# Graph attention on edges: sender and receiver rows summed on TensorE while they are turned, with another order on ScalarE

### What does this kernel compute?

```python
s_proj = jnp.einsum('nf,fhd->nhd', x, Ws) + bs
r_proj = jnp.einsum('nf,fhd->nhd', x, Wr) + br
se = s_proj[senders]
re = r_proj[receivers]
logits = jnp.einsum('ehd,d->eh', mish(se + re), aw) + ab[0]   # mish(x) = x * tanh(softplus(x)), 4 heads of 16
lmax = jax.ops.segment_max(logits, receivers, num_segments=n)
ex = jnp.exp(logits - lmax[receivers])
denom = jax.ops.segment_sum(ex, receivers, num_segments=n)
alpha = ex / denom[receivers]
out = jax.ops.segment_sum(alpha[..., None] * se, receivers, num_segments=n)
...
x = _layernorm(x + out, axis=-1)
```

### Which lines change?

The sums of sender and receiver rows are no longer made on VectorE. TensorE makes them in PSUM, already turned, with an identity as the moving side: one matmul of a pair of gathered columns and two matmuls of receiver columns (64 features each, accumulated in the same place), seven times a group, in two alternating PSUM buffers `zT`. ScalarE's first pass and VectorE's first multiplication read `zT`; the second multiplication writes `mT`, so the seven transposes and ScalarE's copy are gone. The activation passes work on 128 x 896 values as before. ScalarE's round has another order: deviation, rows, weights and squares of older groups first, then the activation of group i.

```diff
--- before.py
+++ after.py
@@ -2064,7 +2064,7 @@
             s_rl = [own(f"gat_recv{k}") for k in range(3)]
             s_so, s_ro = own("gat_sums_out"), own("gat_rows_out")
             s_scat, s_aw, s_prep, s_fill, s_fin = sem("gat_scattered"), own("gat_aw"), own("gat_prep"), own("gat_fill"), own("gat_fill_in")
-            s_z, s_w, s_mish, s_turned, s_copied, s_logit = (own(f"gat_{k}") for k in ("z", "w", "mish", "turned", "copied", "logit"))
+            s_z, s_w, s_mish, s_logit = (own(f"gat_{k}") for k in ("z", "w", "mish", "logit"))
             s_nb, s_rows = own("gat_nbig"), own("gat_turned_sums")
             s_dm, s_f, s_msg, s_sum, s_cen, s_sq, s_var, s_sd, s_res = (own(f"gat_{k}") for k in ("dm", "f", "msg", "sum", "cen", "sq", "var", "sd", "res"))
             s_bc, s_bt, s_sb, s_bs = own("gat_carry"), own("gat_carried"), sem("gat_rim"), own("gat_sums_in")
@@ -2073,8 +2073,7 @@
                 gx = sb("gx", [P, NB, GW, D], F32, c1)
                 rr = sb("rr", [P, 3, D, GW + 1], F32, c1)
                 zsw = sb("zsw", [P, 3, GW, D], F32, c1)
-                zz, sg, ww = (zsw[:, k, :, :] for k in range(3))
-                mi = sb("mi", [P, GW, D], F32, c1)
+                mi, sg, ww = (zsw[:, k, :, :].rearrange("p t d -> p (t d)") for k in range(3))
                 mT = sb("mT", [P, HALVES * P], F32, c1)
                 cr, ct, fB = (mT[:, k * 2 * P:(k + 1) * 2 * P].rearrange("p (q w) -> p q w", q=2) for k in range(3))
                 ms = sb("ms", [P, C, GW + 1], F32, c1)
@@ -2099,7 +2098,7 @@
                 c20 = sb("c20", [P, 1], F32, c1)
                 sB = sb("sB", [P, CW], F32, c1)
                 m68 = sb("m68", [P, 5, C], F32, c1)
-                tp = ps("tp", [P, 1024], c1)
+                zT = ps("zT", [P, 2, 1024], c1)
                 lp = ps("lp", [P, 512], c1)
                 cps = ps("cps", [P, 2, 512], c1)
 
@@ -2181,19 +2180,34 @@
                         pe.wait_ge(s_bc, 2)
                         nc.tensor.transpose(cps[:, 0, 0:D], ct[0:D, 0, :], ident[0:D, 0:D]).then_inc(s_bt, 1)
                         pe.wait_ge(s_aw, 2 * H * 16)
-                        for g in range(NW):
+
+                        def turned_sums(g):
+                            pe.wait_ge(s_gr[g % NB], (g // NB + 1) * GW * 16)
+                            if g >= 3:
+                                pe.wait_ge(s_rl[g % 3], (g // 3) * 16)
+                            if g >= 2:
+                                pe.wait_ge(s_mish, g - 1)
+                            for q in range(HALVES):
+                                z = zT[:, g % 2, q * P:(q + 1) * P]
+                                nc.tensor.matmul(z, gx[:, g % NB, 2 * q:2 * q + 2, :].rearrange("p t d -> p (t d)"), ident[:, :], start=True, stop=False)
+                                for k in range(2):
+                                    last = nc.tensor.matmul(zT[k * D:(k + 1) * D, g % 2, q * P:(q + 1) * P], rr[:, g % 3, :, 2 * q + k], ident[:, :], start=False, stop=True)
+                            last.then_inc(s_z, 1)
+
+                        def logits(g):
                             pe.wait_ge(s_mish, g + 1)
-                            if g:
-                                pe.wait_ge(s_copied, g)
-                            for q in range(HALVES):
-                                last = nc.tensor.transpose(tp[:, q * P:(q + 1) * P], mi[:, 2 * q:2 * q + 2, :].rearrange("p t d -> p (t d)"), ident[:, :])
-                            last.then_inc(s_turned, 1)
-                            pe.wait_ge(s_copied, g + 1)
                             if g:
                                 pe.wait_ge(s_dm, g)
                             for q in range(HALVES):
                                 last = nc.tensor.matmul(lp[:, q * 2 * H:(q + 1) * 2 * H], mT[:, q * P:(q + 1) * P], aw8[:, :], start=True, stop=True)
                             last.then_inc(s_logit, 1)
+
+                        pe.wait_ge(s_fill, NW + 1)
+                        for i in range(NW + 1):
+                            if i >= 1:
+                                logits(i - 1)
+                            if i < NW:
+                                turned_sums(i)
                         pe.wait_ge(s_bc, 3)
                         for q in range(2):
                             last = nc.tensor.transpose(cps[0:C, q, 0:P], m68[:, q, :], ident[:, :])
@@ -2219,7 +2233,7 @@
                             act.wait_ge(s_z, g + 1)
                             if g:
                                 act.wait_ge(s_mish, g)
-                            A.activation(ww, zz, ACT.Relu, bias=c20[:, 0:1], scale=-1.0)
+                            A.activation(ww, zT[:, g % 2, 0:HALVES * P], ACT.Relu, bias=c20[:, 0:1], scale=-1.0)
                             act.drain()
                             A.activation(ww, ww, ACT.Exp, bias=c20[:, 0:1], scale=-1.0)
                             act.drain()
@@ -2230,12 +2244,6 @@
                             A.activation(ww, sg, ACT.Ln, bias=ones[:, 0:1], scale=1.0)
                             act.drain()
                             A.activation(ww, ww, ACT.Exp, scale=-1.0).then_inc(s_w, 1)
-
-                        def turned(g):
-                            act.wait_ge(s_turned, g + 1)
-                            if g:
-                                act.wait_ge(s_logit, g)
-                            A.activation(mT[:, :], tp[:, 0:HALVES * P], ACT.Copy).then_inc(s_copied, 1)
 
                         def limits(g):
                             A.activation(nbt[:, :, :], nbigf[:, g, :].unsqueeze(1).broadcast_to([P, H, GW + 1]), ACT.Copy).then_inc(s_nb, 1)
@@ -2273,20 +2281,17 @@
                         for n in range(NW):
                             fill_in(n)
                         for i in range(NW + 3):
-                            if i < NW:
-                                mish_squares(i)
                             if i >= 3:
                                 deviation(i - 3, GW)
-                            if 0 <= i - 1 < NW:
-                                turned(i - 1)
                             if 0 <= i - 2 < NW:
                                 rows(i - 2)
                             if 0 <= i - 1 < NW:
                                 weights(i - 1)
-                            if i < NW:
-                                mish_inverse(i)
                             if 0 <= i - 2 < NW:
                                 squares(i - 2, GW)
+                            if i < NW:
+                                mish_squares(i)
+                                mish_inverse(i)
                         act.wait_ge(s_dm, NW + 1)
                         A.activation(fB[0:C, :, :], fB[0:C, :, :], ACT.Exp).then_inc(s_f, 1)
                         act.wait_ge(s_dm, NW + 2)
@@ -2339,19 +2344,13 @@
                         dve.drain()
                         dve.sem_inc(s_fill, 1)
 
-                        def messages_in(g):
-                            dve.wait_ge(s_gr[g % NB], (g // NB + 1) * GW * 16)
-                            if g >= 3:
-                                dve.wait_ge(s_rl[g % 3], (g // 3) * 16)
-                            V.tensor_tensor(zz, gx[:, g % NB, :, :], rr[:, g % 3, :, 0:GW].rearrange("p d t -> p t d"), ALU.add).then_inc(s_z, 1)
-
                         def mish(g):
                             dve.wait_ge(s_w, g + 1)
+                            V.scalar_tensor_tensor(mi, sg, 1.0, zT[:, g % 2, 0:HALVES * P], ALU.subtract, ALU.mult)
                             if g:
-                                dve.wait_ge(s_turned, g)
-                            V.scalar_tensor_tensor(mi[:, :, :], sg, 1.0, zz, ALU.subtract, ALU.mult)
-                            dve.drain()
-                            V.tensor_tensor(mi[:, :, :], mi[:, :, :], ww, ALU.mult).then_inc(s_mish, 1)
+                                dve.wait_ge(s_logit, g)
+                            dve.drain()
+                            V.tensor_tensor(mT[:, :], mi, ww, ALU.mult).then_inc(s_mish, 1)
 
                         def maxima(g):
                             a, b = mx[:, g % 2, :, :], mx[:, (g + 1) % 2, :, :]
@@ -2399,8 +2398,6 @@
                         for i in range(NW + 3):
                             if 0 <= i - 1 < NW:
                                 mish(i - 1)
-                            if i < NW:
-                                messages_in(i)
                             if i >= 3:
                                 variance(i - 3, GW)
                             if 0 <= i - 2 < NW:
```

### Where does the old version spend its time?

How to read it: one execution, slowest core, us unless ns; L and a number is a source line. 1 busy time by engine, 2 the same in 40 slices (tenths; PEclk the granted TensorE clock), 3 DMA queues, 4 the chain that set the end, 5 groups by cost and what they waited for, 6 DMA issues and landing times. The chain is left out here.

```text
span 5653.2 us, 54108 instructions
## 1 busy us (share of the span) xinstructions
PE 2726.1 (48%) x11690; PEld 1882.5 (33%) x11690; DVE 3816.3 (68%) x8353; ACT 2387.8 (42%) x5828; POOL 3740.2 (66%) x3545
## 2 busy tenths in 40 slices
PE   1778699997999222327777355512222122220000
PEld 1445455554666122225555344412121111110000
DVE  6999888886777445444444688867777677775554
ACT  2888544444666144431111222255454355551000
POOL 1777577766777177756665666657887476645776
PEclk9888789997999566655555555555555555555555
DMA  1444212222232754422222333363343344442222
GB/s 55 141 142 141 85 55 69 70 65 66 95 99 91 270 143 100 97 72 69 67 68 63 93 113 112 113 212 102 104 115 98 105 145 141 136 129 75 74 74 72
DMA packets 494907, 584.21 MB, mean 103 GB/s; under 512 B 296734, under 2 KB 384189, under 8 KB 487504
## 3 DMA queue, kind: packets, MB, share of 16 engines
q1 hardware_dynamic: 381536, 477.76, 25.8%
q0 software_dynamic: 113136, 103.92, 9.1%
HBM read 257.99 MB, written 323.46 MB: 103 GB/s over the span
## 5 line engine op out<-in xcount | busy, mean ns | idle before, releaser
L1691 POOL DMA_INDIRECT gx<-rows,idx x784 | 764.6, 975 | 381.9 <-issue 221.4
L2173 POOL DMA_INDIRECT gx<-rows,meta x392 | 517.3, 1320 | 129.5 <-issue 118.9
L845 PE MATMUL pa<-hj,hp 128*128 128x392 f32 x1568 | 571.9, 519 | 37.5 <-DVE hj L1085 37.3
L2555 POOL DMA_INDIRECT gx<-rows,meta x392 | 413.6, 1055 | 201.5 <-issue 109.7
L832 POOL DMA_INDIRECT gv<-tab_m,meta x392 | 437.0, 1115 | 161.5 <-issue 119.2
L1408 POOL DMA_INDIRECT xo<-x_rows,meta x392 | 399.4, 1019 | 192.8 <-issue 119.2
L530 POOL DMA_INDIRECT xg<-in_x_dram,meta x392 | 398.6, 1017 | 139.5 <-issue 110.4
L832 POOL DMA_INDIRECT gv<-tab_s,meta x392 | 411.3, 1049 | 119.7 <-issue 119.7
L2773 POOL DMA_INDIRECT gx<-rows,idx x392 | 390.1, 995 | 136.7 <-issue 124.8
L2566 PE MATMUL bnp<-hq,meta 128*1 128x128 f32 x784 | 173.2, 413 | 499.1 <-ACT hq L2614 499.1
L845 PEld LDWEIGHTS pa<-hj,hp 128*128 128x128 f32 x1568 | 313.1, 204 | 263.2 <-DVE hj L1085 52.2
(11 more groups left out here) (534 smaller groups left out, 8293.9 us busy)
## 6 DMA issues: line engine op xcount, KB each, us to landing
sums<-acc SPq DMA_DIRECT2D x49, 1024.0 KB
rows<-o SPq DMA_DIRECT2D x168, 224.0 KB, 2.1
srow<-srcT_d SPq DMA_DIRECT2D x56, 448.0 KB, 4.4
erow<-encT_d SPq DMA_DIRECT2D x56, 448.0 KB, 5.3
rows<-o SPq DMA_DIRECT2D x56, 448.0 KB, 3.2
sums<-acc SPq DMA_DIRECT2D x112, 224.0 KB, 1.9
rows<-res SPq DMA_DIRECT2D x112, 224.0 KB, 2.3
rows<-X SPq DMA_DIRECT2D x56, 448.0 KB, 4.4
```

The lines of the kernel that those rows point to most:

```text
L845: last = nc.tensor.matmul(pa[:, 0:T], hp[:, g % 2, t, :], hj[:, g % 2, t, :], start=False, stop=False)
L1691: pool.indirect_dma_start(out=gx[:, k, q, t, :], out_offset=None, in_=d, in_offset=bass.IndirectOffsetOnAxis(ap=idx[:, k, q, t:t + 1], axi ...
L2173: pool.indirect_dma_start(out=gx[:, g % NB, t, :], out_offset=None, in_=T3s, in_offset=bass.IndirectOffsetOnAxis(ap=meta[:, j, SROW:SROW + ...
L2555: pool.indirect_dma_start(out=gx[:, c % NB, t, :], out_offset=None, in_=T4, in_offset=bass.IndirectOffsetOnAxis(ap=meta[:, c * GW + t, SRO ...
```

### How long did it take before?

| | before |
|---|---|
| median of 3 runs | 5651.65 us (5649.41 to 5655.57) |
| the profiled execution | 5655.13 us, span 5653.2 us |
| TensorE matmul busy | 2726.1 us (48%) |
| VectorE busy | 3816.3 us (68%) |
| ScalarE busy | 2387.8 us (42%) |
| GpSimd busy | 3740.2 us (66%) |
| attention loop, 540 us of it (3840 to 4380) | VectorE 400.8, ScalarE 267.8, GpSimd 424.9, TensorE 124.9 us busy, granted clock 0.50 |

### Faster or slower?

Run time went up by 0.55%.

| | before | changed |
|---|---|---|
| median of 5 runs | 5651.65 us (5647.36 to 5656.64) | 5682.75 us (5676.56 to 5690.42) |
| ratio | | 1.0055, 95% interval 1.004 to 1.007 |
| the profiled execution | 5655.13 us, span 5653.2 | 5690.42 us, span 5688.6 |
| TensorE / VectorE / ScalarE / GpSimd busy in 460 us of the loop (3900 to 4360) | 104.9 / 339.5 / 225.1 / 369.8 us | 264.1 / 294.5 / 205.1 / 332.5 us |
| granted clock there | 0.50 | 0.50 |

A forecast was written before the change was run, and what follows sets the result against it. A ring of ScalarE and VectorE was taken to bound the loop: first activation 8.4 us later, then 589.7 us against 563.9, so 34 us later at group 27, tail unchanged; forecast 5685 us, range 5668 to 5708.

The forecast's parts named there:

- the loop's term: Attention loop, first to last activation: 2 x 21.1 + 25 x 21.9 = 589.7 us against 563.9; with the later start, 34 us later.
- the price of TensorE's work: Sums on TensorE: 42 instructions a group at 0.24 us each, 10.1 us, and 14 logit instructions 3.4 us.
- That gathers set the pace before: Attention loop before the change: GpSimd's gathers set the pace, 20.9 us a group, with slack on VectorE and ScalarE.
- The ring's sum: ScalarE and VectorE in the loop: 13.3 us to centring's end, squares 0.95, five passes 5.4, activation 2.2; 21.9 us a round.
- ScalarE's order: In the loop, squares of group i-2 wait for VectorE's last operation; only behind them does ScalarE start group i's activation.
- The prediction's upper side: Upper part of the range, to 5708 us: TensorE matmuls with a 64-column weight run slower than those priced.
- the second ring, over TensorE: Loop ring through TensorE's logits and sums: 2.2 + 3.4 + 10.1 + 5.4 = 21.1 us, setting only the first two rounds.
- The later first activation: Start of the loop: the first activation starts 10.1 - 1.7 = 8.4 us later.
- The tail: What follows group 27's activation stays as it is.
- The strongest way to the other side: Loop: gathers stay the pace, gain 1.7 us in each of 24 groups, ring overlapped, near 5611 us; faster had 0.05.

### Why was the prediction right?

The forecast was 5685 us, slower by 33; measured were 5682.75 us, slower by 31. The mechanism and the direction came out as forecast. That the number is as close as 2 us is partly luck: the loop's term was 5 us too large, and the price of TensorE's work rests on two errors that cancel.

**The main cause.** The changed kernel is slower because its new ScalarE order makes ScalarE and VectorE take turns. The squares of an older group wait for the last operation of VectorE's round, the activation of the next group waits behind them, and VectorE can't begin its next round without that activation: it is idle for 6.26 us in each. A round takes 21.75 us from the third on, and gathers are ahead of it: GpSimd waits for a free buffer in nearly every round. With the new order alone on the old kernel, and the sums left on VectorE, the kernel took 5718.3 us against 5659.2, with the same idle time of 6.3 us. With only the squares moved behind the activation, the changed kernel took 5643.3 against 5659.2, faster than before: its loop from the first to the last activation fell from 585.1 to 548.7 us, by 36. Making TensorE's sums a round ahead instead, with the turns left in place, took only 6 us from the loop.

Of the 29 us that the two profiles show, 7.9 come before the first activation and 6.5 in the first two rounds, which is TensorE's 9.6 us of sums while the pipeline fills; the other 14.6 come in rounds 3 to 27, where the turns of ScalarE and VectorE set the pace, and these turns also take what the change could have given. With both orders changed so that neither engine waits in a ring, and the same later start, the loop from the first to the last activation took 538.7 us, against 563.9 before and 585.1 in the changed kernel.

**That gathers set the pace before** held from about the seventh group on: rounds of 20.9 to 22.5 us, with VectorE waiting for gathered rows. It did not hold ahead of that. The first six rounds took 16.2 to 19.6 us, since four groups were gathered before the loop began. The prediction used this through the average, 20.9 us a round, and it is where most of the loss lies: the ring of 21.75 us is hardly longer than the old steady round of 21.65, but it is paid from the third round on. Six early rounds lost 18.3 us, the 21 late ones 2.8.

**The ring's sum**, 13.3 us of VectorE's work, 0.95 of squares, 5.4 of passes and 2.2 of activation, 21.9 us, measured 21.75. The parts were durations and distances of unchanged operations read in the trace of before, and the pass that reads PSUM now took 0.99 instead of 1.04 us.

**ScalarE's order.** In ScalarE's queue the squares stand ahead of the activation, and nothing passes them while they wait. The Trainium skill, in "PSUM — Partial Sum Buffer", section "Engine vs sequencer instructions", says the queues of these engines are strictly first in, first out; every trace here agrees, the clearest being the kernel where one moved line took the round from 21.75 to 20.3 us.

**TensorE's work** was put at 0.24 us an instruction, 10.1 us for the 42 instructions of a group's sums. It took 1.36 us for six, 9.5 us a group and 9.6 with the last one's latency. That sum is close, but the price of an instruction was not what the prediction took it for. The 14 instructions on gathered columns took 0.36 us each, more than 0.24. The 28 on receiver columns, with a weight of 64 columns, took 0.16 each, less than 0.24, since they start two at a time, 0.007 us apart, each two by all appearance side by side. The prediction's upper side held 64-column weights that run slower; they ran faster, and the gathered columns slower. The logits took 3.0 us up to the first sum, where the prediction had 3.4. So the second ring, over TensorE, was 20.3 us and not 21.1. It set the first two rounds only, as forecast. That these instructions do not set the steady round is shown by the kernel that makes the sums a round ahead: its steady round stayed at 21.75 us.

**The later first activation** was put at 8.4 us and measured 7.9. **The tail** was put at no change: 44.3 us in both.

**The sizes that were a little off**: 589.7 us for the 27 rounds came out as 585.1, from a ring rounded up from 21.85 and from TensorE's rate. The traces give 29.0 us for the loop where the prediction had 34, and the timed difference was 31.

**The strongest way to the other side** was that gathers stay the limit and gain from the add that is gone. Its gain exists but was not to be had in this order: with the sums a round ahead and the old ScalarE order, gathers did set the pace, at 20.6 us a group instead of 21.8 us, and the kernel took 5635.4 us against 5652.9. The gain of 1.7 us a group that it assumed was 1.2. How much of the 1.2 comes from the add that is gone, and how much from the multiplication that now reads PSUM, no run separates.

### What carries over to other kernels?

In a software-pipelined loop, follow each engine's order once around and add up every closed way: an operation of an old group that waits for the end of another engine's round, placed ahead of what starts that engine's next round, joins the two engines into one ring, and their busy shares say nothing of it. Put what the other engine needs first ahead of what only waits for it, unless it has to wait long itself: with the first passes leading the round while TensorE's sums came late, a round took 29.5 us. And try the order with the change and without it: here the moved work gained 0.3% where no ring was left and lost 0.5% in the order that it came with. Price matmuls of different widths apart, since a group's mean of 0.24 us stood for steps of 0.36 and 0.16 here. A loop that runs on data fetched ahead of time is faster in its first rounds than the fetching allows, so count them apart from the steady ones when you replace one limit by another of the same size.

### What did the runs show of the hardware?

A gather's record on GpSimd is 0.94 us long, but longer beside some VectorE operations. Two rows of the kernel before show one next to the add of two tiles in SBUF:

```profile
4096.27 0.94 POOL L2173 DMA_INDIRECT gx<-rows,meta  x1 [0.30 <-issue]
4097.52 2.40 POOL L2173 DMA_INDIRECT gx<-rows,meta  x1 [0.30 <-issue]
```

The add runs from 4097.42 to 4099.10, and the gather that begins 0.10 us after it ends 0.82 us after it. In the changed kernel the activation's first operation reads one tile in SBUF and one in PSUM, its second two in SBUF:

```profile
4123.23 0.95 POOL L2172 DMA_INDIRECT gx<-rows,meta  x1 [0.31 <-issue]
4124.48 1.70 POOL L2172 DMA_INDIRECT gx<-rows,meta  x1 [0.30 <-issue]
```

Beside the first (4123.10 to 4124.19) the gather keeps its 0.95 us; beside the second (4124.27 to 4125.36) it takes 1.70, and again ends 0.82 us after VectorE's operation. The kernel before with the new ScalarE order alone gives the counterpart to the first. There the same operation, 1.09 us long at 4199.65, has both inputs in SBUF, and the gather beside it begins at nearly the same point:

```profile
4199.75 1.81 POOL L2173 DMA_INDIRECT gx<-rows,meta  x1 [0.30 <-issue]
```

It takes 1.81 us instead of 0.95 and once more ends 0.82 us after VectorE's operation. So what holds the gather here goes with the second input in SBUF; the reading rests on such rows, as no run was made for it alone. The Trainium skill, in "SBUF — State Buffer", section "Who interferes with whom", says that a VectorE instruction with two SBUF inputs contends with a GpSimd instruction that reads SBUF, and that one with at most one SBUF input, outside VectorE's two-port modes, does not contend with GpSimd. These rows agree with both, if a gather, which takes its row numbers from a tile in SBUF, counts as such a reader.

TensorE's busy time in 460 us of the loop went from 105 to 264 us, and its granted clock stayed at 0.50, the level of 1.2 GHz, in both kernels.
